# Attention scores of a sequence in two goes of two banks, the second behind the transposed maxima

## The edit

`scores` takes half of the banks at a time. The half with banks 0 and 1 stands where the whole stood, and waits for the first go of maxima of the sequence ahead; the half with banks 2 and 3 stands behind the transpose of the maxima and ahead of the transposes of the outputs, and waits for the second go of maxima. `scored` counts halves, and each go of maxima waits for its own half. The matmuls and their operands are the same ones; in each half they go round two groups of rows in place of four.

```diff
--- before.py
+++ after.py
@@ -376,15 +376,16 @@
                     pe.matmul(m.ps[4][:, :], m.causal_bf[:, :], bcast(m.ident_bf[:, :], 1, HU), start=True, stop=True,
                               skip_group_check=True)
 
-            def scores(t):
+            def scores(t, u):
                 pe.wait_ge(*stacked(t))
-                pe.wait_ge(*s.maxed(2 * t.b))
+                pe.wait_ge(*s.maxed(2 * t.b - 1 + u))
+                half = range(2 * u, 2 * u + 2)
                 if causal:
-                    for j in range(HU):
+                    for j in half:
                         pe.matmul(m.ps[j][:, :], m.ident_bf[:, :], bcast(m.causal_bf[:, :], 1, NU), start=True,
                                   stop=False, skip_group_check=True)
                 for r in range(NU):
-                    for j in range(HU):
+                    for j in half:
                         rows = slice(32 * j, 32 * j + 32)
                         last = pe.matmul(m.ps[j][:, r * S:(r + 1) * S], m.Qd[rows, t.slot, r, t.half],
                                          m.Kd[rows, t.slot, r, t.half], start=not causal, stop=True,
@@ -411,7 +412,7 @@
                 if on[0] and not on[LAG_T]:
                     keep_up(FIRST if not on[1] else FILLING)
                 if on[LAG_S]:
-                    scores(Item(i, q, LAG_S))
+                    scores(Item(i, q, LAG_S), 0)
                 if w_out is not None and on[LAG_W]:
                     t = Item(i, q, LAG_W)
                     pe.wait_ge(*s.divided(t.b + 1))
@@ -424,6 +425,8 @@
                     pe.wait_ge(*s.oe_ready(t.b - 2))
                     pe.wait_ge(*s.m_ready(t.b))
                     pe.transpose(m.ps[6][:, 0:S], m.M[:, t.par, :], m.c("ident")).then_inc(s.m_turned.sem, 1)
+                if on[LAG_S]:
+                    scores(Item(i, q, LAG_S), 1)
                 if on[LAG_O]:
                     t = Item(i, q, LAG_O)
                     pe.wait_ge(*s.oe_ready(t.b + 1))
@@ -503,7 +506,7 @@
             dve.memset(m.VS[:, :, HD:HD + 1], 1.0)
 
             def maximum(t, u):
-                dve.wait_ge(*s.scored(t.b + 1))
+                dve.wait_ge(*s.scored(2 * t.b + u + 1))
                 if u == 0:
                     dve.wait_ge(*s.m_rest(t.b - 1))
                 dve.tensor_reduce(m.mxs[:, t.par, 2 * u:2 * u + 2, :],
@@ -549,7 +552,7 @@
                 if on[LAG_S]:
                     maximum(Item(i, q, LAG_S), 1)
             rounds(dve, B, DEPTH_A, RING, step)
-    s.close(hi_ready=NC, lo_ready=NC, v_staged=B, scored=B, maxed=2 * B, m_split=B, m_rest=B, m_turned=B, blocked=HU * B,
+    s.close(hi_ready=NC, lo_ready=NC, v_staged=B, scored=2 * B, maxed=2 * B, m_split=B, m_rest=B, m_turned=B, blocked=HU * B,
             m_ready=B, logits=2 * B, exped=2 * B, mixed=B, oe_ready=B, o_turned=B, inverted=B, divided=B, added=B)
     for slot in range(RING // 2):
         s.stacked[slot].base += CHUNK * len(range(slot, NC, RING // 2))
```

## What the kernel has to compute

```python
scores = jnp.einsum('bhqd,bhkd->bhqk', q, k) / jnp.sqrt(jnp.asarray(HEAD_DIM, x_q.dtype))
causal = jnp.triu(jnp.ones((Tq, Tk), bool), k=1)
scores = jnp.where(causal, -jnp.inf, scores)      # in the second call alone
attn = jax.nn.softmax(scores, axis=-1)
out = jnp.einsum('bhqk,bhkd->bhqd', attn, v)
out = out.transpose(0, 2, 1, 3).reshape(Bq, Tq, C)
return out @ Wo.T                                 # not in the first call
```

## Where the time went without the edit

| | before |
|---|---|
| median of 3 runs | 3324.89 us (3320.95 to 3324.92) |
| the profiled execution | 3321.9 us, span 3319.8 us |
| TensorE busy | 2610.0 us, 79% |
| VectorE busy | 2198.7 us, 66% |
| GpSimd busy | 1812.1 us, 55% |
| ScalarE busy | 1561.4 us, 47% |
| first scores (line 389), TensorE, 3072 matmuls | 130.3 us busy, 39.9 us idle before them |
| maxima (line 509), VectorE, 384 | 465.6 us busy, 1218 ns each, 201.5 us idle before them |
| mean granted TensorE clock | 0.914 |

### Profiler output for the unedited kernel

How to read it: one execution, slowest core, us unless ns; L and a number is a source line. 1 busy time by engine, 2 the same in 40 slices (tenths; PEclk the granted TensorE clock), 3 DMA queues, 4 the chain that set the end, 5 groups by cost and what they waited for, 6 DMA issues and landing times. The chain is left out here.

```text
span 3319.8 us, 72323 instructions
## 1 busy us (share of the span) xinstructions
PE 2610.0 (79%) x22340; PEld 1790.9 (54%) x22340; DVE 2198.7 (66%) x5592; ACT 1561.4 (47%) x3062; POOL 1812.1 (55%) x2063
## 2 busy tenths in 40 slices
PE   5889968988778888878997444787788778778873
PEld 3555635666546665535775332465556546555652
DVE  2774656766556675566776977576657747685777
ACT  2654546676337665214664001374257327524641
POOL 2754636666236664158884533475466537554754
PEclk9999989999899999989998676899899889989986
DMA  3212200000000000000000000120022012102200
GB/s 126 90 61 66 79 22 1 0 0 0 1 0 0 0 0 1 0 15 1 0 0 14 13 0 15 50 90 21 15 89 72 0 45 91 41 0 65 86 10 26
DMA packets 98572, 100.21 MB, mean 30 GB/s; under 512 B 10144, under 2 KB 94432, under 8 KB 97760
## 3 DMA queue, kind: packets, MB, share of 16 engines
q1 hardware_dynamic: 98400, 98.04, 9.0%
HBM read 17.06 MB, written 2.10 MB: 6 GB/s over the span
## 5 line engine op out<-in xcount | busy, mean ns | idle before, releaser
L509 DVE TENSOR_REDUCE small<-banks 128x8 f32<-128x1024 f32 x384 | 465.6, 1218 | 201.5 <-PE banks L389 197.8
L357 POOL CAST blocks<-stack 32x512 fp32r<-32x512 f32 x768 | 476.1, 620 | 93.8 <-PE banks L405 37.1
L468 ACT ACTIVATE ring<-banks 128x1024 f32<-128x1024 f32 x384 | 393.7, 1025 | 176.3 <-PE banks L405 168.6
L821 POOL TENSOR_TENSOR small<-small,C 128x4 f32<-128x4 f32 (+1 forms) x144 | 175.5, 1220 | 400.2 <-DVE small L803 400.2
L405 PE MATMUL banks<-blocks,stack 128*128 128x512 f32 x768 | 306.9, 478 | 21.8 <-ACT ring L468 10.6
L1134 ACT ACTIVATE arena<-banks,arena 128x128 f32<-128x128 f32 x512 | 192.4, 457 | 147.1 <-DVE arena L1210 145.6
L366 POOL TENSOR_TENSOR arena<-arena,ring 128x512 f32<-128x512 f32 x96 | 122.6, 1280 | 178.7 <-PE banks L405 114.9
L448 PE MATMUL banks<-ring 128*32 128x128 f32 x6144 | 212.5, 280 | 3.8 <-ACT ring L482 1.8
L1025 PE MATMUL banks<-W,arena 128*128 128x512 f32 x384 | 207.7, 624 | 2.6 <-ACT arena L1177 2.6
L1189 DVE TENSOR_TENSOR arena<-banks,arena 128x512 f32<-128x512 f32 x128 | 87.7, 685 | 181.0 <-ACT arena L1127 181.0
L448 PEld LDWEIGHTS banks<-ring 128*32 128x32 f32 x6144 | 160.2, 111 | 75.5 <-issue 44.7
(11 more groups left out here) (263 smaller groups left out, 6805.4 us busy)
## 6 DMA issues: line engine op xcount, KB each, us to landing
stack<-ring SPq DMA_DIRECT2D x384, 128.0 KB, 2.1
stack<-arena SPq DMA_DIRECT2D x192, 128.0 KB, 2.1
W<-experts SPq DMA_DIRECT2D x4, 1220.0 KB, 5.3
W<-weights SPq DMA_DIRECT2D x1, 4422.0 KB, 15.7
ring<-ctx_t SPq DMA_DIRECT2D x16, 256.0 KB, 2.8
blocks<-small SPq DMA_DIRECT2D x192, 16.0 KB
out<-X SPq DMA_DIRECT2D x8, 256.0 KB, 2.3
C<-consts SPq DMA_DIRECT2D x1, 643.0 KB, 4.2
```

The costliest lines, as they stand in the source:

```text
L357: pool.tensor_copy(m.QB[rows, t.par, :, j, :], m.Qd[rows, t.slot, :, t.half].bitcast(F32)).then_inc(s.blocked.sem, 1)
L468: act.activation(m.PTS[:, (2 * t.at + u) % 3], m.banks[:, 4:6, :], ACT.Exp, scale=scale).then_inc(s.exped.sem, 1)
L509: dve.tensor_reduce(m.mxs[:, t.par, 2 * u:2 * u + 2, :], m.banks[:, 2 * u:2 * u + 2, :].rearrange("p j (r s) -> p j r s", r=NU), AXX, ALU. ...
L821: pool.tensor_tensor(m.rv[:, p, 0:n], m.ve[:, p, 0:n], m.c("minus_half")[:, 0:n], ALU.pow).then_inc(s.rstd.sem, 1)
```

## Measured

Run time went up by 4.4%.

| | before | changed |
|---|---|---|
| median | 3324.9 us (3320.95 to 3328.84, 4 runs) | 3469.97 us (3469.07 to 3474.6, 4 runs) |
| ratio | | 1.0442, 95% interval 1.0426 to 1.0458 |
| span of the profiled execution | 3319.8 us | 3472.5 us |
| TensorE busy | 2610.0 us | 2776.5 us |
| VectorE busy | 2198.7 us | 2206.3 us |

The changed kernel is slower by 145 us. Lines 389, 405, 426 and 509 of before are 390, 406, 427 and 512 here.

What follows compares the result with a forecast made beforehand. It saw two loops of nearly equal length, logits with exponents and VectorE's maxima with scores, and TensorE nearly throughout in the causal call. Terms +8 us first call, +14 causal, +38 expert calls: +60, 3385 us, 3335 to 3425 in 8 of 10 cases.

Steps and rivals of the forecast that it cites:

- splitting costs TensorE more time: Scores in two halves: more TensorE time in each step makes the kernel slower, 3385 us; chance of slower 0.78.
- going round two groups instead of four takes twice as long: First scores: each row group is busy for its own load and product; sixteen matmuls take 1.16 us instead of 0.67.
- The term of 0.49 us a step: First scores cycled over two groups of rows instead of four: 0.49 us more of TensorE in each step.
- waits and slack would take back part of the cost: Attention calls: slack and vanishing waits leave +8 us in the first call, +14 causal, +38 in four expert calls.
- VectorE's idle 0.46 us a step could come back: VectorE before scores: first half computed while second maxima run, so at most 0.46 us in 192 steps, 88 us, saved.
- the turned maxima lose half of the scores as cover: Turned maxima, already waiting 42.1 us for GpSimd, lose half their cover; the second half comes behind that wait.
- The 0.37 us: First call, second half of logits at 210.50: TensorE was said to wait 0.37 us for ScalarE.

## Afterwards

### Why the prediction was wrong: right way, less than half the size

The main cause: the scores' four row groups of TensorE had run side by side, sixteen products in 0.60 us. The change puts a transpose over all 128 rows between the two halves, and then each half takes 0.59 us by itself. In the step read from both traces the stretch into which the second half was put became 0.77 us longer: 0.59 us for the half, the rest where it meets its neighbours. Over 192 steps that is an estimated 148 us, in line with what the six calls of the attention show: TensorE was busy 158 us longer in them (795 to 953), an estimated 11 us of this by a lower clock in the first call, and its idle time fell by only 10 us (107 to 97). The calls grew by 148 us together, the kernel by 145 us.

The second part of the cause is the place. With one small product over all 128 rows put between the two pairs of row groups and the scores left where they were, ahead of the wait for the turned maxima, the scores took even longer (1.31 us in place of 0.62), and yet the five calls in which it stood grew by 58 us only, against 118 us in the changed kernel, since TensorE's idle time in them fell by 48 us, against 13 us. The parting makes the work; behind the turned maxima almost none of it falls into time in which TensorE would have waited.

- **That slower was forecast, because splitting costs TensorE more time, held.** Measured were 3469.97 us against 3324.9, ratio 1.0442 (1.0426 to 1.0458), and the busy time of the first scores went from 130.3 to 261.0 us. The forecast was 3385 us, 3335 to 3425 us in 8 of 10 cases.
- **That going round two groups instead of four takes twice as long was wrong as a reason, and its size too low.** It was read from another sublayer, where sixteen products over two groups of 64 rows took 1.16 us. With the order alone changed to two groups at a time the scores took 0.62 us and the kernel 3325.42 us, against 3325.27 us before. With one small product over all rows put between the pairs, they took 1.31 us and the kernel 3385.18 us. In all these rows the time goes with the number of products in one row group between two products over all rows: a half with one, two and four products per group took 0.26, 0.37 and 0.59 us, and in the other sublayer, with eight per group, 1.09 us passed to the next product (800.99 to 802.08):

```profile
800.99 1.16 PE L1100 MATMUL banks<-arena 64*128 64x128 f32 x16
802.08 0.33 PE L1107 MATMUL banks<-C,arena 128*128 128x128 f32 x1
```

The term of 0.49 us a step measured 0.77 us in the step shown, 0.59 us of it the second half itself. The Trainium skill has two rules that bear on this, in TensorEngine Tiling (Array Packing), Key Properties: different tiles can load weights and multiply in parallel, and a change of the tiling mode drains TensorE. The times fit both, 0.62 us without and 1.31 us with the product between; a drain as such is not seen in the traces.
- **That waits and slack would take back part of the cost was the step that failed.** Of 0.49 us in each of 192 steps, 94 us, the forecast kept 60: +8 us for the first call, +14 for the causal one, +38 for the four of the experts. The stretches between the first and last turned maxima grew by 33, 28 and 87 us (143 to 176, 178 to 206, and 581 to 668), and TensorE's idle time in all of them fell by 10 us, not by 34. In the expert calls the growth is 0.7 us a step, where 0.3 us were forecast; with the parting at the old place it was 0.3 us a step (582 to 621 us), so slack is there, but not at the place to which the change moves the second half.
- **That VectorE's idle 0.46 us a step could come back, 88 us at most, failed with it.** The scores had waited only 18.0 us for the maxima in the whole span and 21.4 us for the DMA of their operands; otherwise they stood behind the second logits and the projection in TensorE's own order. The first half still stands there: in the changed kernel it starts at 2964.52, behind the projection that starts at 2964.20. So there was next to nothing to win, and VectorE's idle time before the maxima went from 201.5 to 195.2 us. An idle time says how long an engine waits, not that the wait which the change removes is the one that ends it.
- **That the turned maxima lose half of the scores as cover was the wrong reading of a right worry.** The first half takes as long as the whole did. The wait grew all the same, from 42.1 to 73.7 us, while the scores' own waits ahead of it went from 39.9 to 2.0 us; that the one took the place of the other is my reading, no run separates them. How much cover is worth was seen with the whole scores moved behind the turned maxima: the wait rose to 185.6 us and the kernel took 3465.19 us, nearly the same loss by a wholly different way, 96 us more idle time in the six calls.
- **A misread row.** The 0.37 us for which TensorE was said to wait for ScalarE ahead of the second logits at 210.50 is the idle time of its weight loads. The products ahead of it end at 210.39 (they start at 209.31 and take 1.08 us), so TensorE itself idled 0.11 us. The sum does not use the number.
- **Not foreseen: the clock of the first call.** Its granted clock fell from 0.94 to 0.84. In the changed kernel:

```profile
216.43 0.30 PE L427 MATMUL banks<-C,small 128*128 128x128 f32 x1 [1.28 <-POOL small L351]
216.66 0.66 PE L390 MATMUL banks<-stack 32*128 32x128 f32 x8
217.25 1.12 PE L437 MATMUL banks<-C,ring 128*128 128x128 f32 x4
218.02 1.20 PE L406 MATMUL banks<-blocks,stack 128*128 128x512 f32 x2
```

```profile
212.00:216.00 4.00, 3.05 (x47) 1.00 0.02 4
217.20:219.00 1.80, 1.80 (x10) 0.50 0.03 9
```

TensorE was granted full speed in 212 to 216 us, idled 1.28 us for GpSimd ahead of 216.43, and from 217.2 on was granted 0.50, the lower of its two levels (1.2 instead of 2.4 GHz): the transposes of the outputs took 1.12 us and the logits 1.20 us, against 0.66 and 0.70 us in the expert call. The first call grew by 33 us, its idle time did not (23.5 us before, 20.6 now), and TensorE was busy 36 us longer in it. 0.77 us in 32 steps are 25 us of these; the other 11 us are my estimate of what the lower clock cost. Why the clock fell more often is not shown: of the waits of this call ahead of the turned maxima, some of 1.09 us have no fall right behind them (around that ahead of 88.19 the granted clock is 1.00 from 84.5 to 100 us), and no run held the clock fixed.

What stays open: halving the products in both halves brought the kernel only to 3431.83 us, more than the length of the halves explains (0.74 us for both, against 0.60 in one go before). The first scores were busy 43 us longer than before, TensorE as a whole 99 us longer in the six calls, at a lower clock (0.897 over the run against 0.914), and idle 12 us longer. What the clock alone cost was not told apart, nor why it fell.

### What to carry to other kernels

Count a stretch of row-tiled products by its longest chain in one row group, and do not break it with a product over all rows: here, splitting a set over four groups into two sets of two, with such a product between, took the scores from 0.62 to 1.31 us, while regrouping the order cost nothing. Before crediting a change with an idle time, find the wait that ends it: VectorE idled 201.5 us ahead of the maxima, but the scores for which it waited had themselves waited only 18.0 us for the maxima and 21.4 us for a DMA, and else followed directly on the work ahead of them in TensorE's queue. Added work on the busiest engine is cheap only where it stands ahead of a wait: of the parting's cost 48 us went into idle time ahead of the wait for the turned maxima, but in the changed kernel, with the second half behind that wait, TensorE's idle time fell by 10 us only.

### What was new about the hardware

Products of different row groups overlapped though they were not issued in turn: with eight products of groups 0 and 1 ahead of eight of groups 2 and 3 all sixteen took 0.62 us, about as long as eight of two groups alone (0.59 us), and they started in four rounds of four, about 0.11 to 0.17 us apart. Over two groups, sets took 0.26, 0.37 and 0.59 us with one, two and four products per group; sixteen over two groups of 64 rows, eight per group, took 1.09 us. One product of 32 columns over all rows in the middle made 0.62 us into 1.31 us.
